# One sparse expert stage with other banks, buffers and layouts, and three attentions in wider pieces

## The diff under test

In the last stage, bank 7 is left to the turned rows of the blocks (block_in) alone; the turned results (block_out) have bank 4. The down products of all blocks use one sum bank, 6, where two took turns. A block's rows are turned and split two blocks ahead of their use instead of one, with three buffers for the high and low parts. On the DMA-issuing engine, the row numbers of the first three blocks are read before the wait for the scattered rows, and a block's rows are issued before its weights. The result rows in DRAM are ordered by partition, so that a partition reads its four tiles of a batch as one stretch. The ranks of the routing of the last batch are found by VectorE in six operations instead of by GpSimd in nine.

In the attentions, the weights of eight heads, 616 columns, are turned in five pieces of 124 (four columns are padding); three pieces go through one bank and one copy, and two through the next, so that a tile takes 10 transposes and 10 value products instead of 12 and 12. The number of copies is the same, four, now of 384 and 256 columns. The masked value matrix of a batch is made by five products instead of three, and is 640 columns instead of 384.

```diff
--- before.py
+++ after.py
@@ -14,12 +14,15 @@
 HG = 4
 NG = H // HG
 GW = HG * KC
-NCH = 3
-CH = -(-GW // NCH)
-GWP = NCH * CH
+PH = 2 * HG
+PW = PH * KC
+NCH = 5
+CH = -(-PW // NCH)
+PWP = NCH * CH
+PARTS = (range(0, 3), range(3, NCH))
 VC = HD + 1
-VW, VSTEP = 126, 6
-OSTEP = 128 + HG * VC - VSTEP
+VW, VSTEP = 126, 18
+OSTEP = 128 + PH * VC - VSTEP
 KS = 96
 NEG = -1e30
 LH, LD = 8, 128
...
@@ -117,9 +120,9 @@
         vrows = sb("vrows", [P, 3 * B * D])
         vall = vrows[0:KC, :].rearrange("k (l n) -> k l n", l=3)
         hm32 = sb("hm32", [KS, HG])
-        cmask = sb("cmask", [CH, NCH, NG, HG])
-        spreadp = sb("spreadp", [KC, GWP])
-        spread = spreadp[:, 0:GW].rearrange("k (h c) -> k h c", h=HG)
+        cmask = sb("cmask", [CH, NCH, 2, PH])
+        spreadp = sb("spreadp", [KC, PWP])
+        spread = spreadp[:, 0:PW].rearrange("k (h c) -> k h c", h=PH)
         kb = sb("kb", [P, 10 * S], f32r)
         kst = kb[0:KS, 0:B * NG * GW].rearrange("r (b g h k) -> r b g h k", b=B, g=NG, h=HG)
         vx = [sb(f"vx{s}", [CH, NCH, H, VC]) for s in range(2)]
...
@@ -132,10 +135,12 @@
         m0u = shared[:, 0:NT * KC // 4].bitcast(u8).rearrange("p (t k) -> p t k", k=KC)
         shifted = [shared[:, s * NG * GW:(s + 1) * NG * GW].rearrange("p (g k) -> p g k", g=NG)
                    for s in range(2)]
-        probs = [shared[:, 2 * NG * GW + s * NG * GWP:2 * NG * GW + (s + 1) * NG * GWP]
-                 .rearrange("p (g k) -> p g k", g=NG) for s in range(2)]
+        probs = [shared[:, 2 * NG * GW + s * 2 * PWP:2 * NG * GW + (s + 1) * 2 * PWP]
+                 .rearrange("p (g k) -> p g k", g=2) for s in range(2)]
         act_out = [sb(f"act_out{s}", [P, 512]) for s in range(2)]
-        pT = [sb(f"pT{s}", [CH, NCH * P])[:, :] for s in range(2)] + [act_out[s][0:CH, 0:NCH * P] for s in range(2)]
+
+        pT = [aw[0:CH, 4 * P + 3 * P * s:4 * P + 3 * P * (s + 1)] for s in range(2)] + [
+            act_out[s][0:CH, 0:3 * P] for s in range(2)]
         oT = [act_out[s][:, 384:512] for s in range(2)]
         rden = sb("rden", [P, H])
         onorm = [sb(f"onorm{s}", [P, H, HD]) for s in range(2)]
...
@@ -462,7 +467,7 @@
         for f in FFNS:
             f.g_banks, f.h_banks, f.y_banks = banks_of(f)
 
-        BLOCK_BANKS, SUM_BANKS = (2, 3, 5), (6, 4)
+        BLOCK_BANKS, SUM_BANK, BACK_BANK = (2, 3, 5), 6, 4
 
         def h_bank(f, k):
             return bank(f.h_banks[k % 3] if f.gated else f.g_banks[k % 4])
...
@@ -642,10 +647,12 @@
                 sp.dma_start(braw[s % 3], f3[bass.ds(e, 1), :, :].rearrange("e p n -> p (e n)")
                              ).then_inc(w_in[s % 3], 16)
 
-            def block_rows(s):
+            def first_row(s):
+                return sp.value_load(row_of[0:1, s:s + 1], min_val=0, max_val=XROWS - BS)
+
+            def block_rows(s, r):
                 if s >= 3:
                     sp.wait_ge(xb_lo, s - 2)
-                r = sp.value_load(row_of[0:1, s:s + 1], min_val=0, max_val=XROWS - BS)
                 sp.dma_start(xb[s % 3], xs_dram[bass.ds(r, BS), :].rearrange("(h p) c -> p h c", p=P)
                              ).then_inc(slot_in[s % 3], 16)
 
...
@@ -658,17 +665,18 @@
             sp.wait_ge(slots_ready, NB + 1)
             for s in range(3):
                 block_weights(s)
+            first = [first_row(s) for s in range(3)]
             sp.wait_ge(rows_out, 16 * 2 * NT)
             for s in range(3):
-                block_rows(s)
+                block_rows(s, first[s])
             for s in range(3, NBLK):
+                block_rows(s, first_row(s))
                 block_weights(s)
-                block_rows(s)
             for j in range(3):
                 sp.wait_ge(results_out[j], 16 * 2 * len(range(j, NBLK, 3)))
             for b in range(NB):
                 sp.dma_start(shared[:, b * 2 * S:(b + 1) * 2 * S].rearrange("p (t n) -> p t n", t=TB),
-                             ys_dram.rearrange("(t p k) d -> p t (k d)", p=P, k=2)[:, tiles(b), :]
+                             ys_dram.rearrange("(p t k) d -> p t (k d)", p=P, k=2)[:, tiles(b), :]
                              ).then_inc(batch_in[b], 16)
             for b in range(NB):
                 sp.wait_ge(x_added, NB * F3.nth + b + 1)
...
@@ -857,7 +865,7 @@
             g.memset(seln[:, 0, :], 0.0)
             g.memset(upto, 1.0)
             g.memset(xinit[:, D + 1:XR], -1.0)
-            g.iota(counted[:, 0:NT], pattern=[[2 * P, NT]], base=0, channel_multiplier=2)
+            g.iota(counted[:, 0:NT], pattern=[[2, NT]], base=0, channel_multiplier=2 * NT)
             g.iota(counted[:, 16:17], pattern=[[0, 1]], base=2 * B * S, channel_multiplier=2)
             g.iota(counted[:, 17:25], pattern=[[B * S, NE]], base=0, channel_multiplier=0)
             g.iota(counted[:, 25:25 + NBLK], pattern=[[1, NBLK]], base=0, channel_multiplier=0)
...
@@ -904,7 +912,6 @@
                     for i in SENT_AT[m % 32]:
                         send_rows(TB * b + i // 2, i % 2)
             enter(7, 3, 3)
-            rank_routes(F3, 3)
             for i in range(2 * TB):
                 send_rows(TB * 3 + i // 2, i % 2)
 
...
@@ -1011,14 +1018,17 @@
                     act.wait_ge(s_used, NSTEP * l + n + 1)
                     if n >= 4:
                         act.wait_ge(pt_ready, 2 * (NSTEP * l + n - 3))
-                    t, g = n // 2, slice(2 * (n % 2), 2 * (n % 2) + 2)
-                    a.activation(probs[t % 2][:, g, 0:GW], shifted[t % 2][:, g, :], ACT.Exp).then_inc(p_ready, 1)
+                    t, g = n // 2, n % 2
+                    a.activation(probs[t % 2][:, g, 0:PW],
+                                 shifted[t % 2][:, 2 * g:2 * g + 2, :].rearrange("p g k -> p (g k)"),
+                                 ACT.Exp).then_inc(p_ready, 1)
 
                 def copy_pT(k):
                     act.wait_ge(pt_ready, 2 * NSTEP * l + k + 1)
                     if k >= 4:
                         act.wait_ge(pv_done, 2 * NSTEP * l + k - 3)
-                    a.activation(pT[k % 4], bank(4 + k % 2, NCH * P)[0:CH, :], ACT.Copy).then_inc(pt_done, 1)
+                    w = len(PARTS[k % 2]) * P
+                    a.activation(pT[k % 4][:, 0:w], bank(4 + k % 2, w)[0:CH, :], ACT.Copy).then_inc(pt_done, 1)
 
                 def copy_oT(t):
                     act.wait_ge(ont_ready, NT * lo + t + 1)
...
@@ -1225,25 +1235,27 @@
                 act.wait_ge(b_down, BK * (s + 1))
                 if s >= 2:
                     act.wait_ge(yr_ps, s - 1)
-                a.activation(yT[s % 2], bank(SUM_BANKS[s % 2], BS), ACT.Copy).then_inc(b_yT, 1)
+                a.activation(yT[s % 2], bank(SUM_BANK, BS), ACT.Copy).then_inc(b_yT, 1)
 
             up_high(0)
             down_high(0)
             up_high(1)
             block_high(0)
+            block_high(1)
             for k in range(BK * NBLK + 5):
                 s = k // 2
+                if k % 2 and s >= 2:
+                    result(s - 2)
                 if k < BK * NBLK:
                     gate(k)
                 if 1 <= k <= BK * NBLK:
                     high(k - 1)
                 if k % 2 == 0 and s + 2 < NBLK:
                     up_high(s + 2)
+                if k % 2 and s + 2 < NBLK:
+                    block_high(s + 2)
                 if k % 2 and s + 1 < NBLK:
-                    block_high(s + 1)
                     down_high(s + 1)
-                if k % 2 and s >= 2:
-                    result(s - 2)
 
 
         @block.vector
...
@@ -1307,6 +1319,18 @@
                     st.link(v.tensor_tensor(lg, lg, bcast(gbias[:], TB, 1), ALU.add))
                 st.link(v.tensor_reduce(lmax[:, c], lg, AX.X, ALU.max))
                 v.tensor_tensor(lsub[:, c, :], lg, bcast(lmax[:, c], NE, 2), ALU.subtract).then_inc(lsub_ready, 1)
+
+            def last_ranks():
+
+                c = tiles(NB - 1)
+                d, m = pairs
+                lg = logits[:, c, :]
+                st.link(v.tensor_tensor(d, bcast(lg, NE, 2), bcast(lg, NE, 3), ALU.is_ge))
+                st.link(v.tensor_tensor(d, d, bcast(tri[:], TB, 1), ALU.mult))
+                st.link(v.tensor_tensor(m, d, d.rearrange("p t a b -> p t b a"), ALU.subtract))
+                st.link(v.tensor_reduce(rank[:, c, :], m, AX.X, ALU.add))
+                st.link(v.tensor_tensor(rank[:, c, :], rank[:, c, :], bcast(least[:], TB, 1), ALU.add))
+                v.tensor_scalar(rank[:, c, :], rank[:, c, :], 0.0, None, ALU.is_lt).then_inc(rank_ready, 1)
 
             def weigh_routes(f, b):
                 r, c = f.route, tiles(b)
...
@@ -1443,15 +1467,15 @@
 
                 def norm(t):
                     dve.wait_ge(pv_done, 2 * NSTEP * l + 4 * t + 4)
-                    o4 = psum[:, 6 * 512:6 * 512 + NG * OSTEP].rearrange("p (g c) -> p g c", g=NG)[:, :, 0:HG * VC
-                        ].rearrange("p g (h c) -> p g h c", h=HG)
```

(79 more changed lines are left out.)

## The program it belongs to

```python
def _xattn(q_in, ctx, mask, ...):            # layers 0 to 2, H = 16, head width 8
    q, k, v = split_heads(q_in @ Wq), split_heads(ctx @ Wk), split_heads(ctx @ Wv)
    scores = jnp.where(mask, -big, jnp.einsum('bhqd,bhkd->bhqk', q, k) / sqrt(8))
    attn = jax.nn.softmax(scores, axis=-1)   # 77 keys
    return jnp.einsum('bhqk,bhkd->bhqd', attn, v)   # ... and @ Wo in layers 0 and 2

def _L3_ffn_ref(x, gate_w, w1, w3, w2):      # B, T, D, F, E = 4, 512, 128, 512, 8
    probs = jax.nn.softmax(jnp.einsum('btd,de->bte', x, gate_w), axis=-1)
    expert_weights, expert_indices = jax.lax.top_k(probs, 2)
    expert_weights = expert_weights / expert_weights.sum(-1, keepdims=True)
    out = jnp.zeros_like(x)
    for i in range(8):
        wi = jnp.where(expert_indices == i, expert_weights, 0.0).sum(-1)
        h = jax.nn.silu(x @ w1[i]) * (x @ w3[i])
        out = out + (h @ w2[i]) * wi[..., None]
    return out
```

## Baseline

| | before |
|---|---|
| time, median of 3 runs | 1590.11 us (1588.14 to 1596.46) |
| profiled execution, its own time | 1586.65 us |
| its span in the profile | 1584.9 us |
| TensorE busy | 1398.1 us (88%) |
| TensorE weight loads busy | 1198.9 us (76%) |
| VectorE busy | 1094.6 us (69%) |
| ScalarE busy | 954.0 us (60%) |
| GpSimd busy | 522.9 us (33%) |
| bytes moved by DMA | 85.22 MB, mean 54 GB/s |

### Its profile

The page is one execution under the profiler, slowest core; times in us unless marked ns, Lnnn a source line. Parts: engine busy times, 40 slices in busy tenths (PEclk is TensorE's granted clock), DMA queues, the critical chain, the costliest instruction groups (busy, mean ns, idle before and its releaser), DMA issues. The chain is left out here.

```text
span 1584.9 us, 24660 instructions
## 1 busy us (share of the span) xinstructions
PE 1398.1 (88%) x8205; PEld 1198.9 (76%) x8205; DVE 1094.6 (69%) x2253; ACT 954.0 (60%) x1883; POOL 522.9 (33%) x866
## 2 busy tenths in 40 slices
PE   6799798999999999899899998799999999627773
PEld 5699576798888888799678876688888888527773
DVE  3677689786666667777467776577777777446664
ACT  3456776666555555666777776566666666326661
POOL 6314531303021220403212101322444444345673
PEclk7799999899999999999999999799999999859997
DMA  6111232120010000102213000760000000034542
GB/s 165 53 36 35 53 140 87 31 71 1 1 40 21 21 18 24 41 22 61 61 49 118 28 1 1 137 103 1 1 14 1 11 4 6 9 130 150 168 148 89
DMA packets 57534, 85.22 MB, mean 54 GB/s; under 512 B 9401, under 2 KB 39537, under 8 KB 56128
## 3 DMA queue, kind: packets, MB, share of 16 engines
q1 hardware_dynamic: 54911, 79.40, 18.2%
q0 software_dynamic: 2496, 4.24, 0.8%
HBM read 57.90 MB, written 15.78 MB: 46 GB/s over the span
## 5 line engine op out<-in xcount | busy, mean ns | idle before, releaser
L1569 DVE TENSOR_TENSOR hhl<-psum,hhl 128x512 fp32r<-128x512 f32 x336 | 230.3, 687 | 94.0 <-ACT hhl L1088 91.6
L1778 PE MATMUL psum<-xh,wl 128*128 128x512 f32 (+1 forms) x520 | 203.7, 392 | 7.7 <-DVE logits L1301 4.2
L1779 PE MATMUL psum<-xl,wh 128*128 128x512 f32 (+1 forms) x528 | 202.3, 383 | 0.0
L1780 PE MATMUL psum<-xh,wh 128*128 128x512 f32 (+1 forms) x528 | 201.8, 382 | 0.0
L1088 ACT ACTIVATE hhl<-psum 128x512 fp32r<-128x512 f32 x336 | 199.4, 594 | 0.7 <-DVE psum L1565 0.7
L1078 ACT ACTIVATE psum<-psum 128x512 f32<-128x512 f32 x208 | 121.3, 583 | 73.8 <-PE psum L1780 72.7
L896 POOL TENSOR_SCALAR shared<-shared,xrd 128x589 f32<-128x589 f32 x128 | 97.8, 765 | 200.0 <-DVE xrd L1663 199.7
L1160 ACT ACTIVATE hhl<-psum 128x512 fp32r<-128x512 f32 (+1 forms) x160 | 95.3, 595 | 108.8 <-PE psum L2175 108.3
L1076 ACT ACTIVATE act_out<-psum 128x512 f32<-128x512 f32 x128 | 76.4, 598 | 119.5 <-PE psum L1780 119.1
L1565 DVE TENSOR_TENSOR psum<-act_out,psum 128x512 f32<-128x512 f32 x128 | 88.9, 695 | 84.1 <-PE psum L1780 75.5
L2078 PE MATMUL psum<-hhl,wl 128*128 128x512 f32 x336 | 135.3, 403 | 11.4 <-DVE hhl L1569 9.3
(11 more groups left out here) (372 smaller groups left out, 3713.3 us busy)
## 6 DMA issues: line engine op xcount, KB each, us to landing
shared<-in_f_dram SPq DMA_DIRECT2D x16, 768.0 KB
shared<-comb_dram SPq DMA_DIRECT2D x10, 1024.0 KB
xs_dram<-wraw SPq DMA_DIRECT2D x2, 4615.0 KB
shared<-comb_dram SPq DMA_DIRECT2D x24, 256.0 KB, 5.3
wraw<-in_f_dram SPq DMA_DIRECT2D x8, 768.0 KB
xn<-in_f_dram SPq DMA_DIRECT2D x7, 768.0 KB
wraw<-in_f_dram SPq DMA_DIRECT2D x9, 512.0 KB
hhl<-qh SPq DMA_DIRECT2D x64, 64.0 KB, 2.0
```

The source lines that it names most:

```text
L1569: v.tensor_tensor(hl[k % 4], h_bank(f, k), hh[k % 4].bitcast(f32), ALU.subtract).then_inc(f.h_ready, 1)
L1778: mm(dst, ll, rh, start=start, stop=False)
L1779: mm(dst, lh, rl, start=False, stop=False)
L1780: return mm(dst, lh, rh, start=False, stop=stop)
```

## Expected

It took TensorE to bound the attentions, and TensorE and GpSimd to set the blocks' floor. Gains of 21, 15, 3 and about 1 us sum to 40, giving 1550 us, range 1539 to 1566, with 0.95 for faster.

## Measured

Change in run time: -2.8%.

| | before | after |
|---|---|---|
| median | 1589.12 us (4 runs, 1586.81 to 1596.46) | 1546.53 us (4 runs, 1541.77 to 1547.79) |
| ratio to before | | 0.9716, 95% interval 0.9691 to 0.9741 |
| span of the profiled execution | 1584.9 us | 1545.0 us |
| TensorE busy | 1398.1 us (88%) | 1376.5 us (89%) |
| VectorE busy | 1094.6 us (69%) | 1103.8 us (71%) |

What follows compares the result with a forecast made beforehand.

Steps and rivals of the forecast that it cites:

- The steady blocks: Sparse-block loop: the wait at the turn of an old result goes; period 6.29 to 5.25 us, 20 blocks at 1.04, 21 us.
- The floor: Sparse-block loop: TensorE, busy 78% of 6.29 us, would need about 4.9 us a block.
- The second floor: Sparse-block loop: GpSimd, idle 1.48 of 6.29 us before each split, needs 4.8 us a block.
- late loads and the one sum bank: Sparse-block loop: loads have less time to land, and the single sum bank asks ScalarE for its copy within about one step.
- the slower outcome: Blocks: ScalarE's late sum copy stops TensorE over 2 us each, attentions gain nothing; 1600 us, chance of slower 0.02.
- The attentions: Three attentions, bound by TensorE: 22 us saved over 48 tiles, less what added work and dense stretches take; 15 us remain.
- The saving of a tile: Attention tiles: two transposes at 0.11 us and two value products at 0.12 us fewer, 0.46 us a tile, 22 us over 48.
- What takes it back: Attentions: 24 added spreading products and wider value masking cost about 5 us; VectorE's dense stretches also lower the gain, leaving 15.
- The last ranks: Routing of the last batch: VectorE idles 5.57 us; six operations of its own should take 2.3, gaining 3 us.
- Earlier row numbers and the read-back in longer stretches: Last stage: row numbers read earlier and result rows read back in longer stretches give about 1 us together.
- The sum of 40 us: Whole kernel: gains of 21 us in blocks, 15 in attentions, 3 in ranks and about 1 in row numbers and read-back.

## Review

### Why the prediction was right, and which of its terms were mis-sized

The main cause of the measured gain, 42.6 us between the medians (1589.12 to 1546.53), is the loop of sparse blocks, which takes 27 us less from its first turned input to the end. In steady state a block took 6.30 us and takes 5.15. Before, TensorE stood for 1.35 us in every block at the turn of an old result, until VectorE was through with an input in the same PSUM bank that had been turned one step before. The change takes that wait away with two parts that need each other. With the input two blocks ahead but the bank shared (and two banks for the sums, as before), the period was 6.31 us; with banks of their own but the input one block ahead it was 6.15, and the wait stood before the block's first product instead; with both it is 5.15. The kernels took 1566.5, 1573.6 and 1546.5 us. A third buffer for the input and the loading of rows before weights are in all three.

- **The steady blocks, forecast at 21 us: right.** The prediction put the new period at 5.25 us, near the 4.9 that TensorE's own work takes, and 20 blocks at 1.04 us. It came to (119.78 - 97.91) = 21.9 us over 19 periods. The floor was well read from the busy share: with half of the weights loaded the period was mostly 4.87 us, with TensorE idle for 0.46 of 38 us. The second floor, the 4.8 us that the prediction gave GpSimd, is as near: in that run GpSimd had 1.2 us in 70 in which it waited for anything but the issue of its own scatters, so by these figures less work for TensorE alone would hardly shorten a block; no run tries it.
- **What keeps it above the floor: named, and small.** The prediction feared late loads and the one sum bank. Both are there as one chain: ScalarE idles about 1 us, in some of the blocks, for weights that land late, its copy out of the sum bank comes after them in its program order, and TensorE waits 0.73 us for the bank. It costs (5.15 - 4.94) x 19 = 4 us in all, measured in a single run with half of the weights loaded, not the 2 us a block of the slower outcome.
- **The first blocks, not in the sum: 4.7 us missed.** From VectorE's first product of gate and up in block 0 to the one in block 3 the kernel went from 18.88 to 14.16 us. The prediction let only 20 steady blocks gain. With the bank shared it was 14.52 there and with the input one block ahead 19.27, so the earlier input does it and the bank has no part: in these blocks no result is turned, and the input of the next block was the wait.
- **The attentions, forecast at 15 us: too high; the saving of a tile was put too low, and what takes it back far too low.** By the traces the three attentions fell by 11.2 us, from 293.7 to 282.5. With the attentions alone put back as before the kernel took 13.0 us more, of which its trace shows 9.9 in the attentions.
  - The saving of a tile. A row of twelve value records was taken for a tile's twelve value products, but each such float32 product is two records, and the row is half a tile. The halves went from 6 and 12 records to 5 and 10, so a tile loses two transposes and four value records, not two and two. A plain tile of the second attention fell from 5.17 to 4.58 us, 0.59 where 0.46 was forecast; kept in all 48 tiles that would be 28 us, by estimate, and not 22.
  - What takes it back, in sum. It was put at 7 us, 5 for the added spreading products and the masks and 2 for stretches dense in VectorE's work, and by the same estimate it was 17. In the second attention TensorE was busy for 96% before (83.90 of 87 us) and is for 93% after; the first two tiles of its first three batches kept at most 0.07 us.
  - The first tile of a batch has the added spreading products, 0.43 us, and its wait behind VectorE's split of the queries grew from 0.39 to 0.72 us: it became 0.11 or 0.12 us longer.
  - In the second tile TensorE's wait behind VectorE's masking of the values grew from 0.20 to 0.80 us, and the mask itself, which the same change made longer, from 0.55 to 0.81. With 384 instead of 640 columns masked the wait was 0.53 us and the tile fell from 5.57 to 5.31. So the mask accounts for 0.27 us of the 0.60. The other 0.33 us, the same as in the first tile, fit VectorE's own work in front of the scores being no shorter when TensorE comes sooner; no run takes that work away, so this part is not shown.
  - The first tile of the third attention was not in the prediction either. It took 7.29 us before and 7.06 with the old attentions put back, and 8.78 to 10.55 in all five traces with wide pieces, those of the kernel after and of the four experiments that keep its attentions.
- **The last ranks, forecast at 3 us: right, 3.3.** Nine operations on GpSimd, with 5.57 us of idle time on VectorE, became six on VectorE from 1375.08 to 1377.51 us. The Trainium skill, page "Trainium Architecture — The Big Picture", section "The five engines, in one table", gives GpSimd as twice as slow as VectorE on streaming elementwise work. The trace shows less than that for the two operations of 128x256 elements that both engines did here: the product with the mask took GpSimd 0.67 us and VectorE 0.42, the subtraction 0.80 and 0.62.
- **Earlier row numbers and the read-back in longer stretches, forecast at 1 us together: 0.9 us, and not firmly shown.** The way from the last ranks to the first turned block fell by 0.9 us, from 20.3 to 19.4; the five other kernels with the earlier row numbers had 19.0 to 20.2 us there, so one pair of traces does not settle it. The read-back did not gain: its wait in the chain that ended last was 3.84 us and is 3.99.
- **Not in the sum: a later start.** The first transpose of the attentions started 3.6 us later than before. That is not the change's price, as far as the runs show: the five kernels with wide pieces, all the same in this part, started it at 45.28 to 50.22 us, and the one with the old attentions at 49.92. The traces differ there in TensorE's granted clock.

That the sum of 40 us meets the 39.9 between the spans is luck. The 4.5 us that the first blocks gave unforeseen and the 4 that the attentions fell short stand against each other. So do the 3.6 us of the later start and what came beyond the forecast elsewhere: 0.9 from the steady blocks, 0.3 from the ranks and 1.8 in stretches that no term named.

The wait on the bank is no whim of the program. The Trainium skill, page "PSUM — Partial Sum Buffer", section "PSUM bank collisions raise a hardware error ⚠️", says that two engines may not be at the same bank and partitions at once and that the hardware does not arbitrate, so users of a bank, even of different columns, must wait for one another. No run here lets two engines into one bank; what the traces show is the price of that order, 1.35 us a block, and where it goes.

### What to carry to other kernels

A wait that recurs in every period is judged by the step at which its producer runs: giving the consumer a buffer of its own moves the wait to the next reader unless the producer is also moved ahead, so both are costed together, and a kernel in which only one is done may show next to nothing of it in steady state, here 0.15 us a block or none. The busy share of the limiting engine in steady state, times the period, gave the new period to within 5%; the rest was one in-order engine held by a late load. A saving on the busiest engine is counted tile by tile: only the tiles in which that engine has no idle time keep it. In the others one looks for work that the same change adds, on this engine or on the one that it waits for.

### What the runs showed of the hardware that was not expected

The start of the program is not steady from run to run, and TensorE's granted clock goes with it. Over the five traces with wide pieces, whose programs are the same up to there, the clock from 20 to 38 us was 0.84, 0.69, 0.69, 0.59 and 0.50, and the first transpose of the attentions then started at 45.28, 48.84, 48.39, 50.22 and 50.01 us. With the old pieces it was 0.63 and 0.50, and the starts 46.58 and 49.92 us. These lines are the windows from 20 to 38 us, after and then with half of the weights. Behind the window and its length stand busy us and instructions of PE, PEld, DVE, ACT and POOL, then the granted clock, the DMA share and GB/s:

```profile
20.00:38.00 18.00, 14.17 (x67) 12.78 (x68) 7.49 (x12) 8.07 (x16) 13.41 (x15) 0.59 0.38 96
```
```profile
20.00:38.00 18.00, 13.63 (x95) 12.24 (x96) 8.38 (x15) 10.05 (x21) 13.18 (x14) 0.84 0.35 87
```

At the third attention the clock also differs, but there it goes with the change. These lines are the windows from 4 to 8 us behind the attention's first transpose, before, after, and with the old attentions put back:

```profile
664.10:668.10 4.00, 4.00 (x37) 3.85 (x37) 1.88 (x3) 2.10 (x5) 3.83 (x5) 1.00 0.37 86
```
```profile
657.25:661.25 4.00, 4.00 (x21) 3.97 (x20) 1.60 (x2) 0.81 (x2) 3.83 (x5) 0.50 0.45 110
```
```profile
666.73:670.73 4.00, 4.00 (x37) 3.85 (x36) 1.88 (x4) 2.11 (x5) 3.83 (x5) 1.00 0.32 73
```

The granted clock there was 1.00 in both traces with the old pieces and 0.50 to 0.64 in all five with the wide ones (0.50, which is the lower level of 1.2 GHz, in the trace after). The first tile took 7.29 and 7.06 us with the old pieces and 8.78 to 10.55 with the wide ones. What TensorE did before it was much alike: in the 7 us ahead of that transpose it was busy for 4.56 before, at a granted clock of 0.85, and for 4.30 after, at 0.90. So this one tile is 1.5 to 3.5 us longer with the wider pieces; why the clock falls there is not shown.

The first tile of the second attention took 7.19 to 10.11 us over the five traces with wide pieces, while plain tiles agree within 0.02 us. So single runs of this kernel differ by some 3 to 5 us in places that an edit does not touch, and small edits are to be read from the tiles or periods that they reach, not from the time.
